# A two-layer recurrent block: projection loops written out, and the turn of the router's logits placed behind the next chunk's queries

## The diff under test

The five hardware loops of the projection phase, which both layers use, become Python loops, so that all four pairs stand in the program one behind another. In layer 0 the turn of chunk c's logits (TensorE) and their copy to `logits` (VectorE) move into chunk c+1: behind its queries and keys on TensorE, behind its last low parts on VectorE. The last chunk's turn and copy stand behind the last pair.

```diff
-            with sp.Fori(0, NCH - 1) as i:          # the same on gpsimd, vector, scalar and tensor
+            for i in range(NCH - 1):
                 chunk_pair(i, True)
             chunk_pair(NCH - 1, False)
...
         @block.vector
...
                     rests(i, u, (2, 3))
+                    if first and 2 * i + u > 0:
+                        logits(*divmod(2 * i + u - 1, 2))
                     if after:
                         transposed(*after)
                     values(i, u)
                     if more:
                         row_statistics(nc, dve, L, i + 1, u, passed)
-                    if first:
-                        logits(i, u)
...
             chunk_pair(NCH - 1, False)
+            if first:
+                logits(NCH - 1, 1)
...
         @block.tensor
...
                 last.then_inc(log_ready, 1)
+
+            def turn_logits(c):
                 wait_apart(pe, logT_done, 2 * (c + 1), passed)
                 for t in range(TT):
                     last = nc.tensor.transpose(ps_l[:, t * P:t * P + 64], logT[:, t * P:(t + 1) * P],
                                                W["ident"][0:64, 0:64])
                 last.then_inc(lt_ready, 1)
...
                     queries_keys(i, u)
+                    if first and 2 * i + u > 0:
+                        turn_logits(2 * i + u - 1)
                     if u == 0:
                         transposes(i, 1)
...
             chunk_pair(NCH - 1, False)
+            if first:
+                turn_logits(2 * NCH - 1)
```

More of the change, by code:

```diff
@@ L535, in _ @@
         def _(pool):
-            with pool.Fori(0, NCH - 1) as i:
+            for i in range(NCH - 1):
                 for u in range(2):
@@ L620, in _ @@
             transposed(0, 0)
-            with dve.Fori(0, NCH - 1) as i:
+            for i in range(NCH - 1):
                 chunk_pair(i, True)
             chunk_pair(NCH - 1, False)
+            if first:
+                logits(NCH - 1, 1)
         @block.scalar
@@ L680, in _ @@
             turned(0, 0)
-            with act.Fori(0, NCH - 1) as i:
+            for i in range(NCH - 1):
                 chunk_pair(i, True)
@@ L758, in _ @@
             transposes(0, 0)
-            with pe.Fori(0, NCH - 1) as i:
+            for i in range(NCH - 1):
                 chunk_pair(i, True)
             chunk_pair(NCH - 1, False)
+            if first:
+                turn_logits(2 * NCH - 1)
 NG2 = NG // B
```

## What the kernel has to compute

```python
x = L0_attn_x
xn = _layernorm(x)
s = _L0_attn_ref(xn, ...)      # qkv = xn @ w_qkv.T + b; 16 heads, softmax over all 2048 tokens
g = _silu(_L0_ffn_ref(xn, ...))
x = x + s * g
xn = _layernorm(x)
s = _L1_attn_ref(xn, ...)      # the same with a band of 64 tokens to either side
g = _silu(_L1_ffn_ref(xn, ...))
x = x + s * g

# in _L0_ffn_ref, for the forward and the inverse branch:
h = jax.nn.gelu(Q_side @ router_w1.T + router_b1, approximate=False)
logits = h @ router_w2.T + router_b2 + expert_bias        # 8 experts
weights = jax.nn.softmax(logits, axis=-1)
```

## The kernel as it stood

| what | value |
| --- | --- |
| median of three runs | 2464.88 us (2455.29 to 2465.14) |
| the profiled execution: time, span | 2465.71 us, 2464.1 us |
| TensorE busy over the span | 2221.7 us (90%) |
| VectorE, ScalarE, GpSimd busy | 1840.2 (75%), 1448.4 (59%), 462.4 us (19%) |
| mean granted TensorE clock | 0.948 of full speed |
| DMA over the span | 231.80 MB, 94 GB/s |
| projection of layer 0 | about 45 to 232 us of the span |
| projection of layer 1 | about 2037 to 2080 us of the span |

### Profiler output for the unedited kernel

One profiled execution on the slowest core, in us unless ns is written; L12 is line 12 of the kernel. 1 busy time (PEld: TensorE's weight loads), 2 busy tenths in 40 slices (PEclk: granted clock), 3 DMA queues, 4 the chain that ended last, 5 costly groups with the idle time before them and its releaser, 6 DMA issues. The chain is left out here.

```text
span 2464.1 us, 44375 instructions
## 1 busy us (share of the span) xinstructions
PE 2221.7 (90%) x14912; PEld 1240.2 (50%) x14912; DVE 1840.2 (75%) x3240; ACT 1448.4 (59%) x2165; POOL 462.4 (19%) x673
## 2 busy tenths in 40 slices
PE   7786899999999999999999999987999986899988
PEld 4564333333333333333333333326888875666688
DVE  5553889999999999999999999922443466798746
ACT  4443177777777777777777777771222222375643
POOL 0000000000000000000000000003555520365645
PEclk8998599999999999999999999999999999597999
DMA  6776700220500500502304002006567459766564
GB/s 208 260 246 191 94 4 6 40 29 3 63 6 8 61 3 12 57 5 32 36 6 56 13 5 63 3 5 173 153 181 167 121 211 361 152 151 138 146 166 129
DMA packets 189121, 231.80 MB, mean 94 GB/s; under 512 B 72720, under 2 KB 122768, under 8 KB 186064
## 3 DMA queue, kind: packets, MB, share of 16 engines
q1 hardware_dynamic: 176048, 210.46, 35.0%
q10 hardware_dynamic: 7184, 14.10, 2.7%
q0 software_dynamic: 5728, 5.00, 0.9%
HBM read 138.97 MB, written 89.13 MB: 93 GB/s over the span
## 5 line engine op out<-in xcount | busy, mean ns | idle before, releaser
L1018 DVE TENSOR_REDUCE a_maxes<-a_ps_a 128x2 f32<-128x1024 f32 x1024 | 1202.2, 1221 | 115.4 <-PE a_ps_a L1139 111.6
L1083 ACT ACTIVATE a_prob<-a_ps_s 128x512 f32<-128x512 f32 (+1 forms) x1376 | 1035.7, 804 | 351.2 <-PE a_ps_s L1165 345.2
L1165 PE MATMUL a_ps_s<-a_Q,a_K 50*128 50x512 f32 x2048 | 594.7, 454 | 89.3 <-ACT a_prob L1083 89.1
L1139 PE MATMUL a_ps_a<-a_K,a_Q 48*128 48x512 f32 x2048 | 552.5, 456 | 26.1 <-DMA a_Q<-s_halves 14.6
L1177 PE MATMUL a_ps_o<-a_prob,a_V 128*17 128x512 f32 x4096 | 542.6, 602 | 0.1
L1165 PEld LDWEIGHTS a_ps_s<-a_Q,a_K 50*128 50x128 f32 x2048 | 278.2, 186 | 505.6 <-ACT a_prob L1083 455.7
L1139 PEld LDWEIGHTS a_ps_a<-a_K,a_Q 48*128 48x128 f32 x2048 | 246.6, 190 | 231.5 <-issue 108.8
L976 POOL DMA_DIRECT2D a_Q<-a_m_parts x128 | 64.3, 503 | 1288.1 <-DVE a_m_parts L1010 1281.3
L1585 DVE CUSTOM_DVE_ANT_0 a_scratch<-a_ps_a,k_mask 128x256 f32<-128x256 f32 (+1 forms) x512 | 178.0, 410 | 34.5 <-PE a_ps_a L1702 32.2
L1645 ACT ACTIVATE a_prob<-a_ps_s 128x512 f32<-128x512 f32 (+1 forms) x256 | 135.3, 583 | 104.2 <-PE a_ps_s L1738 103.0
L1177 PEld LDWEIGHTS a_ps_o<-a_prob,a_V 128*17 128x17 f32 x4096 | 68.2, 95 | 150.1 <-issue 99.7
(11 more groups left out here) (196 smaller groups left out, 2284.7 us busy)
## 6 DMA issues: line engine op xcount, KB each, us to landing
s_halves<-p_parts SPq DMA_DIRECT2D x32, 512.0 KB, 4.8
s_halves<-k_K SPq DMA_DIRECT2D x32, 512.0 KB, 7.5
a_Q<-s_halves SPq DMA_DIRECT2D x186, 64.0 KB, 10.3
a_K<-s_halves SPq DMA_DIRECT2D x42, 256.0 KB, 9.3
s_xT<-p_xT SPq DMA_DIRECT2D x32, 256.0 KB, 3.8
s_cT<-p_cT SPq DMA_DIRECT2D x32, 256.0 KB, 3.6
k_wb<-s_w SPq DMA_DIRECT2D x16, 512.0 KB, 7.8
c_wb<-s_w SPq DMA_DIRECT2D x16, 512.0 KB, 7.2
```

Source lines behind the costliest of these rows:

```text
L1018: nc.vector.tensor_reduce(maxes[:, :, slot, qt, kc], ps_a[:, o:o + 2 * CH].rearrange("p (z k) -> p z k", z=2), AX.X, ALU.max).then_inc(a_d ...
L1083: nc.scalar.activation(prob[:, ring:ring + len(t), :].rearrange("p r q -> p (r q)"), ps_s[:, bank:bank + len(t) * CH], ACT.Exp, scale=scal ...
L1139: last = nc.tensor.matmul(ps_a[:, o + side * CH:o + (side + 1) * CH], Q[rows, q0:q0 + P], K[rows, k0:k0 + CH], start=True, stop=True)
L1165: last = nc.tensor.matmul(ps_s[:, bank + x * CH:bank + (x + 1) * CH], K[rows, k0:k0 + P], Q[rows, q0:q0 + CH], start=True, stop=True)
```

## Expected

TensorE was taken to limit layer 0's projection, busy 152.1 of 186.7 us. Savings of 11.0 (bias copy), 2.9 (gelu), 1.3 (queries) and 1.5 (slow matmuls) sum to 16.7 us, giving 2448 us, range 2438 to 2459.

## On the chip

The kernel now needs 1.0% less time.

The changed kernel took 2437.1 us in the median of four runs (2433.68 to 2439.3), beside 2463.53 for the kernel before: 26.4 us less, a ratio of 0.990 with a 95% interval of 0.9868 to 0.9933. Timed once more with other kernels it took 2443.93 beside 2459.43: 15.5 us less, ratio 0.9911, interval 0.9879 to 0.9942. The ratios are taken over all runs and not from the two medians, whose quotient in the second timing is 0.9937. By the ratios the change saves some 25 us in the first timing (17 to 33 by the interval) and 22 us in the second (14 to 30).

What follows compares the result with a forecast made beforehand.

Steps and rivals of the forecast that it cites:

- wait for the bias copy of the logits: Layer 0's projection: with the turn behind the next chunk's queries and keys, seven of eight 1.57 us TensorE waits go, saving 11.0.
- wait for gelu behind table reloads: Layer 0's projection: straight code keeps only the first load, so two gelu waits fall from 2.83 to 1.39 us, saving 2.9.
- queries waiting for low parts behind a reload: Layer 0's projection: the load starting an iteration costs once 1.53 us at the queries, of which 1.3 was counted as saved.
- TensorE's busy time, low clock: Layer 0's projection: twelve matmuls behind the long gap took 4.51 instead of 3.06 us; 1.5 us saved.
- The table reloads: Layer 0's projection: ScalarE reloads its function table twice per loop iteration; sparing this saves 2.9 us at gelu, 1.3 at queries.
- Layer 1: Layer 1's projection: nothing expected from straight code, since the DMA engines are full, share 1.05 at 355 GB/s.
- Fetching new code, the way to slower: Both projections: every engine fetches six unrolled pairs; 4 us lost each, 24 against 17 saved, ends at 2472; slower 0.06.

## Looking back

### Why the prediction was right in kind and too small in size

Faster by 16.7 us, to 2448, was forecast, with a range of 2438 to 2459. Measured were 2437.1 us, 26.4 us less than the kernel timed beside it and 0.9 us below that range, and in a second timing 15.5 us less by the medians; over all runs the ratios, 0.990 and 0.9911, mean some 25 and 22 us. Whether a median falls just inside or just outside the range is luck, since medians of one program scatter by more than that. The main cause is that TensorE, the limit of layer 0's projection, no longer waits there for ScalarE's bias copy of the logits at the end of each chunk (12.6 us became 1.6), nor behind the reloads of ScalarE's function table that the loop brought (six loads became one). "The stage" is this projection, from TensorE's first turn of normalised rows to the start of its last turn of logits; it shrank from 188.0 to 166.4 us, by 21.6. The turn moved alone gave 12.7 of them, straight code alone 7.8.

| term | forecast | measured |
| --- | --- | --- |
| wait for the bias copy of the logits | 11.0 | 11.0 (12.6 to 1.6) |
| wait for gelu behind table reloads | 2.9 | 1.9 (14.2 to 12.3) |
| queries waiting for low parts behind a reload | 1.3 | 2.3 (3.5 to 1.2) |
| idle at the loop's start, nothing waited for | none | 0.4 |
| TensorE's busy time, low clock | 1.5 | 5.9 (153.4 to 147.5) |
| stage | 16.7 | 21.6 |

**The bias copy: right.** The forecast was that ScalarE's copy has room under the next chunk's queries, and that the gelu waits behind it hardly change. With the turn alone moved, the wait fell from 12.6 to 1.6 us, the gelu wait stayed at 14.4 (14.2 before), and the stage shortened by 12.7. Both halves of the reasoning held.

**The table reloads: right in kind, each term off by 1 us.** The forecast was that straight code spares the reloads and that the gelu waits without one stay at about 1.4 us. The loop on ScalarE loaded its table twice in each iteration, 1283 ns a load; written out, it loads once. With ScalarE's loop alone put back into the changed kernel the stage was 174.4 us, and with all code straight and the reloads forced by one spare exponential for each pair 175.8, against 166.4. So the loop cost by its reloads and not by its branches. Two gelu waits of 2.81 and 2.83 us became 1.54 and 1.55, but others rose from 1.39 or 1.41 to 1.55 or so, which makes 1.9 instead of 2.9; the same rise stands in the trace with straight code alone, so the moved turn is not its cause, which stays open. At the queries the forecast counted the one wait of 1.53 us, while shorter waits at other chunks fell too, from 0.24 to 0.45 down to 0.16 to 0.19 each; with layer 1 alone changed, and so the same code in layer 0, these waits made 4.5 us and not 3.5, so this term is known to about 1 us. The Trainium skill, "ScalarE activation tables: per-element evaluation and per-set limits", section "Table sets in the compiler and the runtime", says that the loads are placed for each block. The load at the start of every iteration agrees: the first iteration loads at its queries' copies, at 52.45 us, where straight code with the same copies ahead of it loads nothing. Why an iteration has two loads and not one was not tried.

**The low clock: mis-sized.** This is the step that failed in size. One stretch of twelve matmuls at 4.51 instead of 3.06 us was read as the whole, 1.5 us; summed over the stage, the matmuls' busy time fell by 5.9 us, the granted clock rising from 0.92 to 0.96. That makes 4.4 of the 4.9 us by which the stage's gain was underrated. The kernel before had five such stretches, which one pair's rows could not show: besides the one read, twelve matmuls took 5.48 us at the first queries, and these rows show the three others and, at 114.60 us, one gap of the same length without such a stretch:

```profile
66.25 5.49 PE L72 MATMUL p_ps_h<-p_xT,k_RT 128*128 128x512 f32 x12 [2.82 <-ACT p_gelu L654]
...
98.57 4.62 PE L72 MATMUL p_ps_qk<-p_xT,k_qkv 128*128 128x512 f32 x12 [0.21 <-issue]
...
114.60 3.06 PE L72 MATMUL p_ps_h<-p_xT,k_RT 128*128 128x512 f32 x12 [2.81 <-ACT p_gelu L654]
...
190.71 6.01 PE L72 MATMUL p_ps_qk<-p_xT,k_qkv 128*128 128x512 f32 x18
```

The changed kernel has two left, at its first queries (24 matmuls in 7.88 us) and behind the one load that remains:

```profile
66.20 4.51 PE L72 MATMUL p_ps_h<-p_xT,k_RT 128*128 128x512 f32 x12 [2.97 <-ACT p_gelu L656]
```

The stretches at 98.57 and 190.71 us begin behind the bias copy's wait and the short turn of logits, but the queries of other chunks, behind the same wait of 1.57 us, took 3.05 or 3.06 us. Why one gap is followed by such a stretch and another is not stays open.

**Layer 1: right, by a reason that was not tested.** Nothing was expected from straight code in layer 1's projection, because the DMA engines are full there. It took 84.1 us before, 83.4 after, and 83.6 with straight code there alone. The DMA share of 1.05 behind that reason is that of the second half; over the whole projection it is 0.97, and TensorE is busy for 75.2 of 84.1 us. The looped projection of layer 1 has no function-table load at all, so the loop's main cost in layer 0 is missing there whatever the DMA engines do.

**Fetching new code, the way to slower: did not happen.** The fear was that unrolled pairs must be fetched as new code, at an assumed 4 us for each. Neither projection lengthened, and the queue that fetches instructions moved 1.93 MB instead of 1.85.

**The rest of the 26.4 us is not the change's.** Of the 4.8 us beyond the stage no mechanism of the change is left: layer 1's projection gave 0.7 in the profiles, and 4 us less between the banded attention's first maxima and its first scores (26.2 instead of 30.3) did not come again in a second profile (30.5). The same program in a second timing gained 15.5 by the medians, and its banded attention ran at a granted clock of 0.90 in one profile and 0.85 in the other, with 336.9 and 343.6 us from its first scores to the end. The 21.6 us of the stage are the change's effect, and lie within the interval of both timings; single medians lie up to some 10 us to either side.

### What to carry to other kernels

Look for function-table loads in a loop on ScalarE: a loop can reload at each turn what straight code loads once, and a load of 1.3 us counts in full where the limiting engine waits behind it (TensorE's wait for gelu was 2.8 us with a load and 1.5 without). A round trip through another engine at the end of a chunk can be put behind work of the next chunk that needs none of its result; and where one engine serves two chains, as ScalarE does the running sums and the gelus, alternating them can free the limiting engine (with the first gelus of a chunk put between the two copies of the running sums, the stage fell by another 11 us, to 155.6). When times of one program scatter by more than the effect, measure the stage.

### What the runs showed that was not expected

The same program's time varies by about 1%, and with it the granted TensorE clock: of 29 runs of the kernel before, the fastest took 2448.12 us at a mean clock of 0.956 and the slowest 2475.47 at 0.946. In the profiles the difference lies mostly in the banded attention, whose clock was 0.85 and 0.90 in two profiles of the change and 0.81 to 0.92 over all kernels run. The longest time from its first scores to the end, 350.2 us, was at 0.81, in the version with the shortest projection (the gelus between the copies and an early table load); a second profile of that version had 342.3. What decides the clock there was not tried.
